# A four-layer graph network: by-source records split between GpSimd and TensorE, by-target permutation moved into layers 0 and 1

**Trace summary.** One profiled execution on the slowest core, in us unless ns is written; L12 is line 12 of the kernel. 1 busy time (PEld: TensorE's weight loads), 2 busy tenths in 40 slices (PEclk: granted clock), 3 DMA queues, 4 the chain that ended last, 5 costly groups with the idle time before them and its releaser, 6 DMA issues. The chain is left out here.

```text
span 5456.6 us, 93687 instructions
## 1 busy us (share of the span) xinstructions
PE 4369.7 (80%) x17613; PEld 2895.0 (53%) x17614; DVE 2812.6 (52%) x8554; ACT 1378.4 (25%) x5419; POOL 3462.7 (63%) x3515
## 2 busy tenths in 40 slices
PE   0399988887477778888796888588877999889996
PEld 0155784443333333222255777477765888667774
DVE  8579767775333334444333444344433555456664
ACT  0100000000200001000022222122214777657774
POOL 3877837776377753777404777477762777547774
PEclk9999759998677769999998999899998999999998
DMA  2100013335233454777502333533352333557776
GB/s 73 26 2 2 2 31 102 102 102 92 58 105 105 105 82 136 210 210 209 124 0 85 105 105 105 87 105 105 105 93 78 105 104 104 83 142 200 204 203 149
DMA packets 228024, 565.43 MB, mean 104 GB/s; under 512 B 65637, under 2 KB 96575, under 8 KB 227958
## 3 DMA queue, kind: packets, MB, share of 16 engines
q0 software_dynamic: 188800, 521.86, 39.1%
q1 hardware_dynamic: 35338, 41.38, 2.4%
q10 hardware_dynamic: 3820, 1.43, 0.1%
HBM read 530.23 MB, written 33.78 MB: 103 GB/s over the span
## 5 line engine op out<-in xcount | busy, mean ns | idle before, releaser
L782 POOL DMA_INDIRECT G<-table,stage x2200 | 2096.4, 953 | 1224.9 <-issue 658.7
L847 PE MATMUL bank<-G,sel 128*125 128x256 f32 (+2 forms) x2640 | 1157.7, 533 | 395.3 <-DMA G<-table,stage 330.2
L847 PEld LDWEIGHTS bank<-G,sel 128*125 128x125 f32 x2640 | 456.6, 210 | 1129.3 <-issue 532.3
L872 DVE TENSOR_TENSOR acc<-bank,acc 125x256 f32 (+2 forms) x660 | 339.4, 514 | 860.6 <-PE bank L847 856.0
L1103 PE MATMUL bank<-sel,G 128*128 128x125 f32 x3520 | 553.5, 285 | 248.0 <-DMA G<-table,stage 188.2
L1103 PEld LDWEIGHTS bank<-sel,G 128*128 128x128 f32 x3520 | 482.8, 193 | 341.7 <-issue 199.1
L560 POOL DMA_INDIRECT records_s<-stage_rec,stage x400 | 498.5, 1246 | 205.3 <-issue 117.9
L782 POOL DMA_INDIRECT G<-table_src,stage x440 | 431.5, 981 | 224.1 <-issue 130.1
L782 POOL DMA_INDIRECT G<-table_pt,stage x440 | 424.4, 965 | 154.5 <-issue 130.1
L1112 PE MATMUL bank<-l2w,hbuf 128*125 128x256 f32 x1760 | 456.3, 382 | 0.0
L1147 ACT ACTIVATE hbuf<-bank 128x250 f32<-128x250 f32 x440 | 166.6, 379 | 917.8 <-PE bank L1103 917.8
(11 more groups left out here) (257 smaller groups left out, 6664.0 us busy)
## 6 DMA issues: line engine op xcount, KB each, us to landing
G<-table,stage POOLq DMA_INDIRECT x2200, 2.8
G<-table_pt,stage POOLq DMA_INDIRECT x440, 2.8
G<-table_src,stage POOLq DMA_INDIRECT x440, 3.8
records_s<-stage_rec,stage POOLq DMA_INDIRECT x400, 2.6
table<-acc SPq DMA_DIRECT2D x25, 250.0 KB
table<-acc SPq DMA_DIRECT2D x50, 125.0 KB
table_pt<-hbuf SPq DMA_DIRECT2D x25, 126.0 KB
table_src<-acc SPq DMA_DIRECT2D x1, 3149.4 KB
```

The lines of the kernel that those rows point to most:

```text
L782: pool.indirect_dma_start(gathered(width, r), None, table, bass.IndirectOffsetOnAxis(ap=stage[:, r:r + 1], axis=0))\
L847: nc.tensor.matmul(bank[q][0:P, 0:width], sel[:, r % NSEL, :], gathered(width, r), start=(r % 2 == 0), stop=(r % 2 == 1)).then_inc(summed, 1)
L872: nc.vector.tensor_tensor(row, bank[r // 2 % NPS][0:P, 0:width], row, ALU.add).then_inc(added, 1)
```

**Timings so far.**

| what | before |
| --- | --- |
| time, median of 3 runs | 5463.27 us (5460.71 to 5463.75) |
| the profiled execution's own time | 5458.32 us |
| its span | 5456.6 us |
| TensorE, VectorE, GpSimd, ScalarE busy | 80%, 52%, 63%, 25% |
| setup, up to layer 0's first gather | 785 us |
| layer 0: gathers | 785 to 1350 us |
| projection, two norms, store | up to layer 1's first gather at 1457 us |
| layer 1, first sum: gathers | 1457 to 2008 us |
| first gather of layer 1's second sum | 2120 us |

**Reference program.**

```python
# layer 0, with h0 = relu(layer_norm(x)); by source: a row h0[dst] is added to node src
support = h0 @ weight
x = x + segment_sum(edge_weight[:, None] * support[dst], src) + bias
# layer 1, by target: two GCN convolutions (norm = dis[src] * dis[dst], dis = rsqrt(in-degree + 1)), a skip path
h  = relu(layer_norm(x))
y  = gcn_conv(layer_norm(h) @ Wm1 + bm1, edges, W1, b1)
y  = gcn_conv(gelu(y), edges, W2, b2)
x  = x + h @ Ws + bs + layer_norm(gelu(y)) @ Wm2 + bm2
# layers 2 and 3: a weighted GCN block and an attention layer over the same edges
```

**Patch.** The setup scatters 225 columns of by-source records by GpSimd and permutes the other 175 (7 for each tile) by two products each, one for packed indices and one for weights, between the degree products; both parts are added. The by-target permutation leaves the setup: packed targets go aside of layer 0's sum (400 products), weights aside of layer 1's first sum (400 products), with the one-hot scaling on ScalarE. Layer 0's rows are normalized and projected in the setup, before the gathers, so that the sum goes straight into x and the projection behind the sum is gone. Weight preparation and layer 0's norm statistics go to ScalarE; the degree arithmetic goes to the start of layer 0's block. The core of the diff:

```diff
-EW_SETUP = 100
+PUTS = 7
+BY_PE = PUTS * TILES
 # GpSimd, setup
-                peeled(pool, n_groups // 2, scatter)
+                for n, c in enumerate(range(BY_PE, COLS)):
+                    h = n // HALF % 2
+                    if n % HALF == 0:
+                        wait_if(pool, sent[h], 16 * n_sent[h])
+                    n_sent[h] += 1
+                    pool.indirect_dma_start(records_s, bass.IndirectOffsetOnAxis(ap=adr_s[:, c:c + 1], axis=0),
+                                            rec_in_s[:, c, :], None).then_inc(sent[h], 16)
 # VectorE, setup
+                def of_tile(b, q):
+                    target_rank(dve, b, q)
+                    hots(b * 2, 0)
+                    hots(b * 2 + 1, 1)
+                    if not isinstance(b, int) or b < TILES - 2:
+                        one_hots(b + 2, q)
 # TensorE, setup: 25 tiles of h0 turned and multiplied by w0, then
+                def put(i, q, k):
+                    j = i * PUTS + k
+                    pe.wait_ge(part_scaled, j + 1)
+                    pe.wait_ge(chunk_built, j + 1)
+                    nc.tensor.matmul(bank[6][:, 0:CHUNKS], put_part[:, 0, k, :], put_chunk[:, q * PUTS + k, :],
+                                     start=first, stop=last)
+                    nc.tensor.matmul(bank[4][:, 0:CHUNKS], put_part[:, 1, k, :], put_chunk[:, q * PUTS + k, :],
+                                     start=first, stop=last).then_inc(put_used, 1)
+                def of_tile(i, q):
+                    for k in range(PUTS):
+                        put(i, q, k)
+                        if k == PUTS // 2:
+                            add_batch(i * 2, 0)
                     add_batch(i * 2 + 1, 1)
-                peeled(pe, COLS // BATCH // 2, two_batches)
+                over_tiles(pe, of_tile)
 # aside of a sum, one column of edges for each chunk
+        def permute(name, values, into):
             def on_pe(pe, it, r):
+                j = it * GROUP + r
+                pe.wait_ge(scaled_, j + 1)
+                pe.wait_ge(chunks_of_, j + 1)
+                nc.tensor.matmul(bank[into][:, 0:CHUNKS], aside_part[:, r % 8, :], aside_chunk[:, r % 4, :],
+                                 start=isinstance(j, int) and j == 0, stop=isinstance(j, int) and j == COLS - 1)\
+                    .then_inc(put_, 1)
+            def build_hots(dve, it, r):
+                j = it * GROUP + r
+                if not isinstance(j, int) or j >= 8:
+                    dve.wait_ge(scaled_, j - 4)
+                nc.vector.tensor_tensor(aside_hot[:, r % 8:r % 8 + 4, :], count_up(SLOTS, 4), each(part_d, j, 4, SLOTS),
+                                        ALU.is_equal).then_inc(hots_of, 1)
+            def build_chunk(dve, it, r):
+                j = it * GROUP + r
+                wait_if(dve, put_, j - 3)
+                nc.vector.tensor_scalar(aside_chunk[:, r % 4, :], iota_n[0:P, :], col(chunk_d, j), None, ALU.is_equal)\
+                    .then_inc(chunks_of_, 1)
+            def scale(act, it, r):
+                j = it * GROUP + r
+                act.wait_ge(hots_of, it * (GROUP // 4) + (r // 4 + 1))
+                wait_if(act, put_, j - 7)
+                nc.scalar.activation(aside_part[:, r % 8, :], aside_hot[:, r % 8, :], ACT.Copy, scale=col(values, j))\
+                    .then_inc(scaled_, 1)
 # the layers
-        sum_over_edges(table0, D, weight=ew_s, by_source=True, biases=(b0_r[0:1, :],), first=True, aside=edge_weights())
-        project("l0p", acc, 2, w0, D, None, add_to_x, on_scalar=False, stats_of=(x, D))
-        layer_norm("ln1", x, hbuf, D, ACT.Relu, next_stats=True)
+        targets, targets_put = permute("targets", packed_d, 6)
+        weights_d, weights_put = permute("weights", wgt, 4)
+        sum_over_edges(table0, D, weight=ew_s, by_source=True, biases=(b0_r[0:1, :],), dest=x, aside=(targets,),
+                       prelude=(degrees_dve, degrees_act), epilogue=unpack_targets)
+        layer_norm("ln1", x, hbuf, D, ACT.Relu, next_stats=True, stats_src=x)
-        sum_over_edges(table1, D + 1, aside=skip_path())
+        sum_over_edges(table1, D + 1, aside=(skip_path(), weights_d), epilogue=keep_weights)
```

More of the change, by code:

```diff
@@ L66, in wait_if, with peeled @@
         eng.wait_ge(sem, value)
-def peeled(eng, n, body, first=0):
-    body(first)
-    with eng.Fori(first + 1, n - 1) as i:
+def peeled(eng, n, body):
+    body(0)
+    with eng.Fori(1, n - 1) as i:
         body(i)
@@ L109, in run_steps, with beside, at_step @@
         step(STEPS, r)
+def beside(eng, asides, which):
+    def at_step(it, r):
+        for a in asides:
+            a[which](eng, it, r)
+    return at_step if asides else None
 def over_tiles(eng, body):
@@ L328, in prepare_weights_pe, with prepare_weights_act @@
             last.then_inc(setup_mm, 1)
-        def prepare_weights_dve(dve):
[L331 to L338, removed]
+        def prepare_weights_act(act):
+            for n, (_a, o) in enumerate(blocks):
+                act.wait_ge(setup_tr, n + 1)
+                nc.scalar.activation(o, bank[n % 2][:, 0:128], ACT.Copy).then_inc(setup_tc, 1)
+            act.wait_ge(setup_mm, 2)
+            for i in range(2):
+                nc.scalar.activation(w11[:, i, :], bank[2 + i][:, :], ACT.Copy, scale=g1_c[:, i:i + 1]).then_inc(setup_w, 1)
+            for j in range(4):
+                last = nc.scalar.activation(bm_c[:, j:j + 1], bank[4][:, j:j + 1], ACT.Identity, bias=bm1_c[:, j:j + 1])
+            last.then_inc(setup_w, 1)
+            act.wait_ge(setup_mm, 3)
+            for j in range(4):
+                nc.scalar.activation(wm2[:, j, :], wm2[:, j, :], ACT.Copy, scale=g2_c[:, j:j + 1])
+            act.wait_ge(setup_mm, 4)
+            lin = bank[7][:, 0:4].rearrange("p (a b) -> p a b", a=2)
+            nc.scalar.activation(wlin[:, :, 0:4:2], lin, ACT.Copy, scale=0.2)
+            nc.scalar.activation(wlin[:, :, 1:4:2], lin, ACT.Copy, scale=-0.2)
+            nc.scalar.activation(wa_b[:, 0:D], wa_b[:, 0:D], ACT.Copy, scale=0.8)
+            act.wait_ge(setup_mm, 5)
+            nc.scalar.activation(b11_r[0:1, :], bank[6][0:1, :], ACT.Copy).then_inc(setup_w, 1)
@@ L362, in slots_by @@
             counted, summed, passed = sem(f"{name}_counted"), sem(f"{name}_summed"), sem(f"{name}_passed")
-            def on_dve(dve):
-                done = [0]
-                def link(ins):
-                    done[0] += 1
[L369 to L385, removed]
+            done = [0]
@@ new lines, in link, with count_dve @@
+            def link(dve, ins):
+                done[0] += 1
+                ins.then_inc(step, 1)
+                dve.wait_ge(step, done[0])
+            def count_dve(dve):
+                link(dve, nc.vector.tensor_copy(node_f, nodes_i))
+                link(dve, nc.vector.tensor_scalar(tmp, node_f, 1.0 / P, 0.5 / P - 0.5, ALU.mult, ALU.add))
+                link(dve, nc.vector.tensor_scalar(tmp, tmp, ROUND, None, ALU.add))
+                link(dve, nc.vector.tensor_scalar(hi, tmp, ROUND, None, ALU.subtract))
+                link(dve, nc.vector.scalar_tensor_tensor(local, hi, -float(P), node_f, ALU.mult, ALU.add))
+                for b in range(TILES):
+                    nc.vector.scalar_tensor_tensor((mask, tmp)[b % 2], hi, float(b), ones_e, ALU.is_equal, ALU.mult,
+                                                   accum_out=count[:, b:b + 1]).then_inc(step, 1)
+                    done[0] += 1
+                    if b:
+                        dve.wait_ge(step, done[0] - 1)
+                dve.wait_ge(step, done[0])
@@ L410, in make_mask @@
[L410 to L418, removed]
+            masks, ranks = (mask, tmp), (rank, node_f)
@@ new lines, in ranks_at_once @@
+            def ranks_at_once(dve):
+                base = done[0]
+                for b in range(TILES):
+                    q = b % 2
+                    if b > 1:
+                        dve.wait_ge(step, base + 3 * b - 3)
+                    nc.vector.tensor_scalar(masks[q], hi, float(b), None, ALU.is_equal).then_inc(step, 1)
+                    dve.wait_ge(step, base + 3 * b + 1)
+                    nc.vector.tensor_tensor_scan(ranks[q], ones_e, masks[q], start[:, b:b + 1], ALU.mult, ALU.add)\
@@ L419, in bucket @@
                         .then_inc(step, 1)
[L420 to L423, removed]
+                    dve.wait_ge(step, base + 3 * b + 2)
                     nc.vector.copy_predicated(slot, masks[q].bitcast(I32), ranks[q]).then_inc(step, 1)
-                make_mask(0, 0)
-                over_tiles(dve, bucket)
                 done[0] += 3 * TILES
@@ L428, in on_dve, with rank_of_tile @@
                 dve.wait_ge(step, done[0])
[L430 to L434, removed]
+            def rank_of_tile(dve, b, q):
+                base = done[0]
+                wait_if(dve, step, b * 3 + base - (3 if not isinstance(b, int) or b > 1 else 10 ** 6))
```

(232 more changed lines are left out.)

285 lines of the change are left out of this document (112 added, 173 removed).

**After the run.** New time over old: 0.9488, so faster.

The kernel takes 5182.08 us (median of 4 runs, 5181.54 to 5186.2) against 5463.51 us before (also 4 runs): a ratio of 0.9488 with a 95% interval of 0.9474 to 0.9502, 281 us less. The profiled execution's span is 5179.9 us.

| stage | before | after | change | forecast |
| --- | --- | --- | --- | --- |
| setup, to the first gather | 785.1 | 521.5 | -263.5 | -265 |
| layer 0's gathers | 565.1 | 559.9 | -5 | +20 |
| to layer 1's first gather | 107.1 | 89.6 | -17.5 | -15 |
| layer 1's first gathers | 550.8 | 565.0 | +14 | +55 |
| to the second sum's first gather | 112.1 | 110.4 | -2 | none named |

What follows compares the result with a forecast made beforehand. TensorE, not GpSimd's scatter, was taken to bound the kernel until the first gather; gathers paced layers 0 and 1. 5463 - 265 (setup) - 15 (between layers) + 20 (layer 0) + 55 (layer 1): about 5255 us, range 5190 to 5310.

Steps and rivals of the forecast that it cites:

- Setup: Before the first gather: TensorE binds, not the scatter; the first gather comes near 520 us, minus 265 us.
- the degree products: In the setup: 165 us before, mostly at half clock; kept between long products, estimated at half of that, 90 us.
- The start: In the setup: TensorE's projection and permutation products were estimated to start near 155 us.
- The unpacking: In the setup, ahead of the first gather: some unpacking, given no size of its own, in the first gather near 520 us.
- The scatter: In the setup on GpSimd: 225 transfers, each 1.5 us, end near 425 us, off the path.
- Between the layers: Between layers 0 and 1: the projection goes and statistics come back, minus 15 us.
- Layers 0 and 1: Both layers pay for added products: layer 0 plus 20 us over 25 steps, layer 1 plus 55 us with waits.
- 17.8 us of a step: In layer 0: TensorE's busy 17.8 us of 20.8 becomes 20.8, no slack; a step was taken as 21.5 us.
- Its 55 us: In layer 1: 11.8 us of products onto some 10.8 make a step 22.6 instead of 20; with waits plus 55 us.
- The rival, a clock at half in both layers: In layers 0 and 1: in-order waits keep the clock at half, a step near 37 us, kernel about 6000; slower 0.04.

**Why the range was missed although the direction was right.**

**The main cause.** The change took 281 us off, and 263.5 us of it are the setup: the first gather moved from 785.1 to 521.5 us. TensorE ends the setup before and after: the first gather follows its last product by 5.6 and by 4.4 us. Its long stretch of products began 75.5 us earlier; 150 permutation products fewer at 0.74 us make 111 us; the small products that count degrees went from 165.1 to 92.3 us, 73 us; the rest is a few us. Three runs bear on it. With the degree products put back behind the permutation alone, the first gather came 74.2 us later and the granted clock in them was 0.50 instead of 1.00. With 25 products less on each of the two sums (six columns a tile by TensorE, not seven) TensorE ended 36 us earlier, 0.73 us for each product, and the first gather came 26.6 us earlier, as VectorE then waited 9.2 us for the scattered records. With one table load in place of 25 ahead of TensorE's start it came 34.6 us earlier. What brought the start forward by 75.5 us was not undone by itself; that share is read from the two traces.

**Setup, right in the main.** The forecast said that TensorE, not the scatter, binds, that 350 products cost 258 us and the degree products about 90 us between long products, and that the first gather comes near 520 us. It came at 521.5, TensorE's stretch took 347.8 us, the degree products 92.3 us. That the first gather fell so close is in part luck, as two misses cancelled. The start, estimated at 155 us, was 169 us: ScalarE ahead of it spent 1.28 us on each of 25 table loads that the forecast had not seen, and with one load left it was 134.8 us. The unpacking, for which the forecast's terms leave some 17 us, held the first gather back by 4.4 us. The scatter ended at 444 us, not 425, with 1.6 us a transfer instead of 1.5, still off the path.

**Between the layers, right.** Minus 15 us was forecast, minus 17.5 us measured.

**Layers 0 and 1, wrong: the step that failed.** The forecast let the two layers pay 75 us (20 and 55) for the products beside their sums, with TensorE as the new bound. They paid 9 us: layer 0's gathers took 5 us less, layer 1's 14 us more. GpSimd stayed the bound: over 505 us of layer 1 its idle time, 119.7 us, is its own pause ahead of each issue, and no wait for another engine. The forecast took TensorE's busy time, 17.8 us of a step (16 gathers) of 20.8 us in layer 0, as the work that it had to do, added the new products and found no slack. But the record of a product is longer than the distance at which the next one follows, and ahead of a wait this surplus counts as busy. In layer 1 after the change (start, duration):

```profile
1399.54 0.90 PE L1331 MATMUL bank<-G,acc 125*128 125x440 f32 x2
1400.28 0.60 PE L949 MATMUL bank<-G,sel 128*125 128x257 f32 x2
1400.71 0.90 PE L1331 MATMUL bank<-G,acc 125*128 125x440 f32 x2
```

A pair shows 0.90 + 0.60 us, but its products follow each other after 0.74 and 0.43 us: the next pair starts 1.17 us after the first, under the 1.25 us of a gather's issue. By these distances, as an estimate, the 12 products beside and 16 sums of a step in layer 0 before were 15.8 us of work, not 17.8, and with 16 beside them 18.7, not 20.8. In layer 1 the 16 sums are 6.9 us and the skip path about 1 us (0.22 and 0.86 us for each tile of 17.6 gathers), together not 10.8 but 7.9, and the whole step about 19.7 us, not 22.6. Both lie under the gathers' 20 us, layer 1 only just. The Trainium skill, "Trainium Kernel Development and Optimization", section "Performance Expectations", calls matmul busy time a bad metric for how close a kernel is to its roofline (the hardware's limit), because matmuls are pipelined. This trace agrees that it misleads: with the aside products cut to half their columns TensorE's busy time fell from 99% to 84% of layer 1 and the gathers took 562.6 us instead of 565.0. For layer 1 the forecast did count the summing products at the full clock, and the clock did rise from 0.81 to 1.00; what it added on top was the inflated busy time. Its 55 us do not follow from its own step either: 22.6 us in place of 20 make 65 us over 25 steps, and 440 gathers are 27.5 steps.

**What layer 1 did pay.** With its aside left out its gathers took 550.6 us and one issue on GpSimd 947 ns; with it, 565.0 us and 981 ns. The 14 us are a slower issue of the same gathers. Halving TensorE's columns left the issue at 975 ns, halving VectorE's as well at 977 ns, so neither width is the cause; the one-hot rows and the number of instructions were not tried alone. ScalarE's scaling is not needed for it: layer 0 before the change, with 12 products of a step beside its sum and ScalarE busy for 3.9 of 100 us, had the slow issue already (its gathers, 800 to 1300 us):

```profile
L782 POOL DMA_INDIRECT G<-table,stage x388 | 381.3, 983 | 118.9 <-issue 116.7 <-ACT stage L762 2.2
```

So layer 0 had paid this price before, and its issue after the change, 970 ns, is no slower. The forecast had no term for it.

**The rival, a clock at half in both layers (about 6000 us), did not come about:** the granted clock is 0.97 over layer 0's gathers (530 to 1060 us) and 1.00 over layer 1's. In layer 1 that goes with the products beside the sum: with them left out it was 0.76, near the 0.81 before the change. The rival took its half clock from the setup's degree products and put it down to waits of TensorE; the traces do not bear that out for them. With the degree products behind the permutation the clock was 0.50 while TensorE was busy for 80 of 80 us and waited 0.1 us ahead of all of them; in the kernel before, the same products at 0.50 waited 0.2 us. What makes it fall there stays open.

**What to carry to other kernels.**

Before adding work to an engine beside a stage, measure its slack by the start-to-start distance of its instructions, where they follow each other without a wait, against the pacer's, not by its busy share: here TensorE at 70% busy had room for 400 large products beside layer 1's sum, and at 86% for 100 more beside layer 0's. Short products in one long row ran at clock 0.50 in this kernel, although TensorE waited 0.1 us ahead of all of them; laid between long ones they ran at 1.00, which saved about 75 us. When work is split between two engines, the end of each decides: 77 us of slack at the scatter's end said that TensorE had been given a column or so too many, and one column less took 20 us off the kernel.

**What the runs showed of the hardware that was not expected.**

A loop on ScalarE loaded its activation table in every one of 25 passes, 1.28 us each, although only one function stood in it; with the first pass written ahead of the loop one load is left, at 10.61 us, before ScalarE waits for x, and TensorE's permutation began 34.6 us earlier. The Trainium skill, "ScalarE: Activation LUTs", section "What ACT_TABLE_LOAD costs", puts a load at about 1283 ns. The trace agrees, with a mean of 1283 ns for the 25.

The issue of an indirect gather on GpSimd is not a constant: 947 ns in layer 1 without the permutation beside it, 981 ns with it, and over 440 gathers this 15 us was the whole price of 400 large products.

TensorE's granted clock fell to half while the engine was busy. In a row of 800 passes of 50 columns behind the long products it read 0.50 over a stretch of 80 us, all of them busy, at 0.21 us a pass; with the same passes laid between long ones it stayed at 1.00, at 0.115 us a pass. Why is open.
